# Masks of two batches on GpSimd, first rows prepared tile by tile, one weight's scale and one batch's statistics moved later

**Profile.** One profiled execution on the slowest core, in us unless ns is written; L12 is line 12 of the kernel. 1 busy time (PEld: TensorE's weight loads), 2 busy tenths in 40 slices (PEclk: granted clock), 3 DMA queues, 4 the chain that ended last, 5 costly groups with the idle time before them and its releaser, 6 DMA issues. The chain is left out here.

```text
span 925.6 us, 14163 instructions
## 1 busy us (share of the span) xinstructions
PE 795.3 (86%) x4799; PEld 390.3 (42%) x4799; DVE 797.2 (86%) x1226; ACT 696.8 (75%) x1168; POOL 318.8 (34%) x511
## 2 busy tenths in 40 slices
PE   7303288779999999998889999999999999999857
PEld 3102155556766666765633333333333333333234
DVE  5899887888999999999677888888888888999877
ACT  3889987666877877877737777777777777777766
POOL 6153300101534343343345333333333333334414
PEclk9755599999999999999988999999999999999979
DMA  9505040000011011011951222163307320400018
GB/s 314 196 1 182 0 182 1 1 1 1 1 36 35 1 36 35 1 35 42 124 77 36 44 44 45 39 95 44 45 2 133 44 40 6 90 2 2 1 23 171
DMA packets 49239, 51.12 MB, mean 55 GB/s; under 512 B 7568, under 2 KB 38544, under 8 KB 48656
## 3 DMA queue, kind: packets, MB, share of 16 engines
q1 hardware_dynamic: 44224, 46.42, 22.6%
q0 software_dynamic: 4944, 3.81, 2.5%
HBM read 34.34 MB, written 15.47 MB: 54 GB/s over the span
## 5 line engine op out<-in xcount | busy, mean ns | idle before, releaser
L1530 DVE TENSOR_REDUCE mem<-ps 128x2 f32<-128x1024 f32 x256 | 305.4, 1221 | 51.9 <-PE ps L950 47.8
L680 ACT ACTIVATE mem<-ps 128x512 f32<-128x512 f32 x512 | 281.1, 612 | 90.1 <-PE ps L929 86.9
L929 PE MATMUL ps<-mem 99*128 99x512 bf16 x512 | 179.6, 385 | 4.6 <-ACT mem L680 0.6
L950 PE MATMUL ps<-mem 96*128 96x512 bf16 x512 | 155.7, 385 | 5.0 <-DVE mem L1530 4.6
L970 PE MATMUL ps<-mem 128*32 128x512 f32 x1024 | 136.2, 605 | 0.0
L929 PEld LDWEIGHTS ps<-mem 99*128 99x128 bf16 x512 | 48.9, 97 | 170.4 <-ACT mem L680 110.6
L1449 DVE TENSOR_TENSOR mem<-mem 128x1024 f32<-128x1024 f32 x64 | 78.3, 1224 | 0.0
L1448 DVE TENSOR_TENSOR mem<-mem 128x1024 f32<-128x1024 f32 x64 | 77.9, 1218 | 0.4
L899 PE MATMUL ps<-mem 128*128 128x128 f32 x512 | 72.9, 286 | 5.2 <-ACT mem L631 5.1
L888 PE MATMUL ps<-mem 128*128 128x512 bf16 x256 | 65.7, 379 | 6.1 <-DVE mem L1508 6.1
L883 PE MATMUL ps<-mem 128*128 128x512 bf16 x256 | 65.8, 379 | 3.6 <-ACT mem L626 3.5
(11 more groups left out here) (236 smaller groups left out, 1362.8 us busy)
## 6 DMA issues: line engine op xcount, KB each, us to landing
mem<-q_parts SPq DMA_DIRECT2D x96, 128.0 KB, 4.3
q_parts<-mem SPq DMA_DIRECT2D x24, 256.0 KB, 3.1
mem<-in_x SPq DMA_DIRECT2D x4, 1024.0 KB, 9.2
mem<-in_L_ffn_w_gate SPq DMA_DIRECT2D x4, 1024.0 KB, 14.5
mem<-in_L_ffn_w_up SPq DMA_DIRECT2D x4, 1024.0 KB, 6.7
mem<-in_L_ffn_w_down SPq DMA_DIRECT2D x4, 1024.0 KB, 6.8
out<-mem SPq DMA_DIRECT2D x15, 256.0 KB, 2.8
out<-mem POOLq DMA_DIRECT2D x13, 256.0 KB, 3.9
```

The costliest lines, as they stand in the source:

```text
L680: act.activation(PT[:, g % 2 * TB + n // G, n % G, :], ST[:, BANKS[n], :], ACT.Exp, scale=HD ** -0.5).then_inc(e_ok, 1)
L929: pe.matmul(ST[:, BANKS[n], :], KS[0:ROWS, d, k, t * P:(t + 1) * P], QS[0:ROWS, d, G * k + j, :], start=True, stop=True).then_inc(st_ps, 1)
L950: ins = pe.matmul(SM[half(u, c)][:, h, :], QS[0:KROWS, d, G * k + 2 * (c % 2) + h, t * P:(t + 1) * P], KS[0:KROWS, d, k, :], start=True, s ...
L1530: v.tensor_reduce(MX[:, g % 2, 2 * (c % 2):2 * (c % 2) + 2, c // 2:c // 2 + 1], SM[half(u, c)], AX.X, ALU.max, negate=True).then_inc(mx_ok, 1)
```

**Old kernel.**

| what | value |
| --- | --- |
| time, median of 3 runs | 927.66 us (927.27 to 928.22) |
| the profiled execution's own time | 927.73 us |
| its span | 925.6 us |
| mean granted TensorE clock | 0.938 |
| busy TensorE, VectorE, ScalarE, GpSimd | 795.3, 797.2, 696.8, 318.8 us |

**Reference program.**

```python
sim = heads(ctx @ Wq.T) @ heads(ctx @ Wk.T)                    # 4 x 512 x 512, one matrix for a batch
mask = sim >= (153rd largest of the row)
A = sigmoid(sim) * mask
x = x_norm * (1 - g) + g * 0.5 * (A + A.T) + x                 # learned graph
n = layernorm(x)                                               # row mean, row variance
xq = round(n * 128 / max|n| of the row)                        # per-row scale
gate, up = xq @ ternary(w_gate).T, xq @ ternary(w_up).T        # ternary: scale is mean |w|
x = x + bitlinear(fwht(silu(gate) * up), ternary(w_down))      # again a scale per row
x = x + attention(layernorm(x), ctx, ctx)                      # 32 query heads of 16
x = x + fp8_matmul(layernorm(x), weight)
```

**Patch.** GpSimd masks batches 2 and 3, each tile with a compare and a multiply, where VectorE did it with one operation a tile. The four tiles of batch 0 are each added, measured and sent to ScalarE by themselves. VectorE evacuates two chunks of the second weight and ScalarE six, where each did four. VectorE takes one quarter of the third weight's magnitudes, and that weight's scale, rounding and signs come some steps later. The statistics of batch 1 move into step 0, those of batch 3 into steps 4 to 7, and its deviations and scales into steps 8 to 10.

```diff
--- before.py
+++ after.py
@@ -219,7 +219,7 @@
     def by_scalar(k):
-        return k < NW + 4 or k >= 2 * NW
+        return k not in (NW + 1, NW + 2)
     const, gam_ld, wqk_ld, late = (sem(n) for n in ("identity_loaded", "gamma_loaded", "wqk_loaded", "hadamard_fp8_weight_loaded"))
     cset = sem("ones_set")
...
@@ -247,6 +248,8 @@
     def zt(t):
         return Z0 if t == 0 else ZT
+
+    SHARE = {1: (0, 1, 2), 2: (3, 4, 5), 3: (6, 7)}
     def sum_bank(i):
...
@@ -520,11 +525,15 @@
                     act.activation(TH[:, i, :], SIM[:, i, :], ACT.Tanh, scale=0.5).then_inc(th, 1)
             def deviations(b):
-                act.wait_ge(gm_ok, b + 1)
-                if b:
-                    act.wait_ge(xr_ok, b)
+                act.wait_ge(gm_ok, b)
+                act.wait_ge(xr_ok, b)
                 for i in range(b * TB, (b + 1) * TB):
                     act.activation(XH[:, i % TB, :], m["X"][:, i, :], ACT.Abs, bias=nmean[:, i:i + 1]).then_inc(xh_ok, 1)
+
+            def first_deviations(few):
+                for t in few:
+                    act.wait_ge(first_mean, t + 1)
+                    act.activation(XH[:, t, :], m["X"][:, t, :], ACT.Abs, bias=nmean[:, t:t + 1]).then_inc(xh_ok, 1)
             def evacuate(n, few):
                 for at in few:
@@ -565,34 +574,34 @@
             act.wait_ge(ws_ok, 2)
             ternary(1, (0, 1))
             ternary(1, (2, 3))
-            evacuate(1, range(4))
-            act.wait_ge(ab, 1)
-            deviations(0)
-            magnitudes(2, (0, 1))
+            first_deviations(range(3))
+            evacuate(1, (0,))
+            first_deviations((3,))
+            evacuate(1, range(3, NW))
             def between(i, c):
-                if (i, c) == (0, 0):
-                    magnitudes(2, (2, 3))
-                elif (i, c) == (0, 1):
+                if (i, c) in ((0, 0), (0, 1)):
+                    magnitudes(2, (c + 1,))
+                elif (i, c) == (0, 2):
+                    magnitudes(2, (3,))
+                elif (i, c) == (0, 3):
                     deviations(1)
-                elif (i, c) == (0, 2):
+                elif (i, c) == (1, 0):
                     act.wait_ge(ws_ok, 3)
                     weight_rounded(2, (0,))
-                elif (i, c) == (0, 3):
-                    weight_rounded(2, (1,))
-                elif (i, c) == (1, 0):
-                    weight_rounded(2, (2, 3))
                 elif (i, c) == (1, 1):
-                    weight_signs((0, 1))
+                    weight_rounded(2, (1, 2))
                 elif (i, c) == (1, 2):
+                    weight_rounded(2, (3,))
+                    weight_signs((0,))
+                elif (i, c) == (1, 3):
+                    weight_signs((1,))
+                    deviations(2)
+                elif (i, c) == (2, 0):
                     weight_signs((2, 3))
-                elif (i, c) == (1, 3):
-                    deviations(2)
                 elif i == 2:
-                    if c == 2:
-                        deviations(3)
-                    evacuate(2, (2 * c, 2 * c + 1))
+                    evacuate(2, SHARE[c])
             def quantise(k, c):
...
@@ -656,7 +667,18 @@
                         act.activation(XNT, TC.rearrange("p (a b) -> p a b", a=KT), ACT.Copy).then_inc(nt_ok, 1)
                     if i < 4:
                         between(i, c)
-            act.wait_ge(c_ok, 1)
+                    if (i, c) in LATE:
+                        late_deviation(LATE[i, c])
+
+            LATE = {(8, 0): 0, (8, 1): 1, (8, 2): 2, (9, 0): 3}
+
+            def late_deviation(t):
+
+                act.wait_ge(gm_ok, B - 1)
+                if t == 3:
+                    act.wait_ge(xr_ok, B)
+                act.activation(XH[:, t % 3, :], m["X"][:, 3 * TB + t, :], ACT.Abs, bias=nm3[:, t:t + 1]).then_inc(xh_ok, 1)
+
             steps(tile_step)
             act.wait_ge(ys_ok, NT)
             quantise(NT - 1, 0)
@@ -737,6 +759,8 @@
                 if n:
                     evacuated(pe, n * NW - 4)
                 pe.wait_ge(act_sum, n + 1)
+                if n == 2:
+                    pe.wait_ge(vec_sum, 1)
                 pe.matmul(ps[:, 4, 0:4], m["ONES"], PART[:, n, :], start=True, stop=True).then_inc(sum_ps, 1)
             def turned(n, few):
@@ -761,7 +785,10 @@
                     ins.then_inc(trn, 1)
             def graph(b, few=range(TB)):
-                pe.wait_ge(ab, TB * (b + 1))
+                if b < 2:
+                    pe.wait_ge(ab, TB * (b + 1))
+                else:
+                    pe.wait_ge(ab_pool, TB * (b - 1))
                 for t in few:
                     i = b * TB + t
                     if i >= 4:
@@ -902,13 +929,14 @@
                         normal_turned(i - 4)
                     if i == NT + 1:
                         rows(0, 0, 0, c)
-                    if (i, c) == (0, 1):
+                    for t in {(0, 0): (8,), (0, 2): (9,), (0, 3): (10,), (1, 0): (11,), (1, 1): (12,), (1, 2): (13,), (1, 3): (14, 15)}.get((i, c), ()):
+                        graph(t // TB, (t % TB,))
+                    if (i, c) == (0, 3):
                         total(2)
-                    for t in {(0, 1): (8,), (0, 3): (9,), (1, 0): (10,), (1, 1): (11,), (1, 2): (12, 13), (1, 3): (14, 15)}.get((i, c), ()):
-                        graph(t // TB, (t % TB,))
-                    if i == 2:
-                        turned(2, (2 * c, 2 * c + 1))
+                    if i == 2 and c:
+                        turned(2, SHARE[c])
                     if (i, c) == (3, 1):
+                        pe.wait_ge(c_ok, 1)
                         evacuated(pe, 3 * NW - 2)
                         for q in range(IT):
                             ins = pe.matmul(Dn, ONESB, m["WDT"][:, q, :], start=q == 0, stop=q == IT - 1)
...
@@ -1088,7 +1115,23 @@
                                    ALU.mult, ALU.add).then_inc(thf, 1)
-            pool.wait_ge(ab, NT)
+            def masked(b):
+                for i in range(b * TB, (b + 1) * TB):
+                    pool.tensor_scalar(SIM[:, i, :], SIM[:, i, :], cbits[:, i:i + 1], None, ALU.is_ge)
+                    pool.drain()
+                    pool.tensor_tensor(SIM[:, i, :], SIM[:, i, :], TH[:, i, :], ALU.mult).then_inc(ab_pool, 1)
+
+            def rows_rstd(n, few):
+                pool.wait_ge(gv_ok, n + 3)
+                pool.tensor_tensor(rstd[:, few], var[:, few], m["NHALF"][:, few], ALU.pow).then_inc(gr_ok, 1)
+
+            pool.wait_ge(ab, 1)
+            pool.drain()
+            masked(2)
+            rows_rstd(0, slice(0, TB))
+            masked(3)
+            pool.drain()
+            pool.wait_ge(ab, 2 * TB)
             pool.memset(TOP, LOW + QB - 1)
             pool.memset(ONESB, 1.0)
             pool.memset(PICK, 0.0)
...
@@ -1129,6 +1170,9 @@
                 if down:
                     spread(i - 4)
                     parts(i - 4)
+                if i == 8:
+                    pool.wait_ge(gv_ok, 5)
+                    pool.tensor_tensor(rs3, var3, m["NHALF"][:, 0:TB], ALU.pow).then_inc(gr_ok, 1)
                 if i == 4:
                     for piece, value in ((m["KS"][KROWS:ROWS, :, :, :], 1.0), (m["ZR"], 0.0),
                                          (m["V"][:, :, :, :, HD:HD + 1], 1.0), (m["V"][:, :, :, :, HD + 1:VW], 0.0)):
@@ -1377,8 +1421,8 @@
                     v.bn_aggr(mv[:, i, :], st[:, i, :])
                 v.drain()
                 v.tensor_scalar(nmean[:, b * TB:(b + 1) * TB], mv[:, b * TB:(b + 1) * TB, 0], -1.0, None, ALU.mult).then_inc(gm_ok, 1)
-                if b in (0, B - 1):
-                    few = slice(0, TB) if b == 0 else slice(TB, NT)
+                if b == 2:
+                    few = slice(TB, 3 * TB)
                     v.tensor_scalar(var[:, few], mv[:, few, 1], EPS, None, ALU.add).then_inc(gv_ok, 1)
             def deviation(b):
@@ -1403,41 +1447,58 @@
             def between(i, c):
-                if (i, c) == (0, 2):
+                if (i, c) == (0, 0):
+                    add_rows((2 * TB - 1,))
+                elif (i, c) == (0, 1):
+                    add_rows((8,))
+                    row_stats(1)
+                elif (i, c) == (0, 3):
+                    add_rows((9,))
+                elif (i, c) == (1, 0):
                     weight_scale(2)
                     deviation(1)
-                elif (i, c) == (0, 3):
-                    add_rows((8,))
-                elif (i, c) == (1, 0):
-                    add_rows((9,))
+                    add_rows((10,))
                 elif (i, c) == (1, 1):
-                    add_rows((10,))
+                    add_rows((11,))
                 elif (i, c) == (1, 2):
-                    add_rows((11,))
+                    add_rows((12,))
                     row_stats(2)
-                    add_rows((12,))
                 elif (i, c) == (1, 3):
                     add_rows((13, 14, 15))
```

(84 more changed lines are left out.)

**Outcome.** About level: a run takes 0.46% more time than it did.

The changed kernel takes 933.17 us (median of 10 runs, 928.95 to 934.55); the kernel before, run beside it, takes 929.29 us (926.93 to 931.73). The ratio is 1.0046, 95% interval 1.0030 to 1.0063: slower, by about 4.3 us. The profiled executions lie 6.7 us apart (spans 925.6 and 932.3), because the one of before was 1.6 us under its median and the one of after 0.9 over. A single profile therefore places time to about 2 or 3 us, except where a stretch repeats in several kernels.

The account below looks back on a forecast made before the run. VectorE was taken to set most of the order until tile 3, TensorE the settled tiles. First product 5 + tiles 0 and 1 1.5 + tile 2 3.5 - late work 2 = 8 us, from 927.7 to 919.7, range 915.5 to 924.5.

Parts of the forecast that it names:

- tiles 0 and 1: Tiles 0 and 1, after the first product: the better spread of work gives about 1.5 us more.
- The late work: Last batch's statistics, reductions and scale operations, about 7 us, in seven TensorE-bound tiles with 1.1 us slack each: costs 2 us.
- Tile 2: Tile 2 loses a block of statistics and a reduction, 2.47 + 2.27 us; TensorE's 18.07 of 24 allows some 3.5.
- The first product: VectorE's first multiplication of a chunk of tile 0, at 137.46 us before: expected about 5 us earlier.
- TensorE's sums: At the start, first batch's rows can't start before these sums, still at the lower clock; not all 5.3 us returns.
- GpSimd's masks off the critical path: At the start, GpSimd masks two batches, 10 us each, ready near 118 and 134; TensorE wants the fourth past 140.
- The way to slower that was named: Late work not hidden (7 us), reductions waiting for ScalarE, tile-by-tile chain bringing only 4: 930.7 us; slower 0.04.

**Why the prediction was wrong.**

The change was forecast at 919.7 us, 8 us faster; it measured slower, ratio 1.0046 (1.0030 to 1.0063). The main cause is the last batch's statistics, put into steps 4 to 10: steps 3 to 10 (from tile 0's scale to tile 8's on VectorE) take 154.31 us in place of 144.28, 10.0 us more, where 2 were forecast. With those statistics put back alone, steps 3 to 10 took 145.21 us, and every kernel that had them late took 153.5 to 154.3. In the profiles this is 8.0 of about 14.6 us between forecast and outcome; the start of the stage (3.2 us) and tiles 0 and 1 (2.8 us) make up nearly all the rest. What the move gave back in step 2 stands against it (below): as a whole it cost the change about 2.4 of its 4.3 us, with an uncertainty of about as much.

- **The late work was priced at 2 us, since VectorE had 1.1 us of slack in each settled step. This is the step that failed.** (Settled steps are those from step 4 on, with nothing put in between.) The 1.1 us was the difference between the busy time (15.86) and the length (17.00) of a stretch. Little of it is free time: 0.49 us is one gap in that stretch that the steps around it don't have, and the rest is short gaps of 0.07 to 0.14 us. In the step of 17.60 us from tile 5's scale to tile 6's the gaps come to 0.96 us, and a single wait is longer than 0.2 us (0.25). TensorE busy for 17 of 17 us did not bound it either: with one 0.60 us reduction added to VectorE in each of steps 4 to 15 of the kernel before, the steps grew by 0.94 us (18.54 in place of 17.60), and the kernel by about 9.6 us (ratio 1.0103, 1.0064 to 1.0142). A step grew by more than the reduction because it also pushed a 1.22 us add into GpSimd's work, where it took 1.63. In the changed kernel, steps 4 to 6, with one tile's statistics more on VectorE (0.69 and 0.18 us), grew by 0.8 us each, and step 8, with two maxima and three deviations, by 2.55.
- **Tile 2 was to give 3.5 us.** It gave 3.4, but the agreement is luck, of two errors. Taking the statistics out gave 8.1 us in the kernel before (25.02 to 16.92, from the first product of step 2 to tile 0's scale in step 3): 5.3 us of VectorE's own work, and a 2.74 us wait of VectorE for a silu, which stood behind the deviations on ScalarE. TensorE's 18.07 busy us of 24, which were to allow only 3.5, were no bound. And the third weight's later signs and evacuations, for which there was no term, took back 4.8 us: with that weight handled as before in the changed kernel, the stretch fell from 21.67 to 16.91. So the late place costs 9 to 10 us and returns 7 to 8: alone, in the kernel before, it measured 0.9981 (0.9960 to 1.0002), and taking it out of the change improved the ratio from 1.0046 to 1.0021. It loses about 2.4 us there, and the rest of the loss is in what follows.
- **The first product was to come 5 us earlier.** It came 1.8 us earlier (135.68 in place of 137.46). Of the 5.3 us that eight masks fewer save VectorE, 1.8 went because the other eight, beside GpSimd, took 0.90 us each instead of 0.67: the settling of the first batch, the short operations behind its statistics, began 3.4 us earlier (125.38 in place of 128.76). From there to the second batch's adds it took 5.0 us (to 130.41) instead of 2.3, so 0.6 us was left. The remaining 1.2 came behind it, where one reduction took the place of the second batch's statistics and of one of its adds. The prediction had no term for VectorE held up while GpSimd works. It had one for TensorE's sums, and there the changed kernel lost nothing: the profile shows no wait of VectorE from 106.99 to 135.68. The masks on GpSimd and the rows tile by tile bring nothing together: with the new order of steps 0 to 2 (the third weight later, the second batch's statistics in step 0) and the late statistics, but all masks on VectorE and the first rows together, the first product came at 135.14. Either of the two without the other loses: with all masks back on VectorE in the changed kernel it came at 137.48, and with masks on GpSimd and late statistics only at 140.78, against 136.92 with the late statistics alone, as VectorE then waited 4.3 us for TensorE's sums. The Trainium skill, page "SBUF — State Buffer", section "Who interferes with whom", says that VectorE and GpSimd share one pair of ports, that an instruction of VectorE with two inputs in SBUF contends with a GpSimd instruction that reads SBUF, that a scaling in a mode of two ports contends too and whichever engine issued first blocks the other, and that a reduction never contends. The trace agrees: the settling's first multiply of four elements started at 125.38 and ended at 126.43, when GpSimd's multiply ended (126.41), while three maxima just ahead of it took 1.86 us, 0.62 each, beside GpSimd.
- **Tiles 0 and 1 were to give 1.5 us.** They cost 1.3 (40.31 to 38.97): the second batch's maximum and the weight's scale moved from step 0 into step 1, whose length VectorE sets, and TensorE then waited 5.0 us for VectorE's add of row tile 13 before the last graph sum. Step 0 got 1.9 us shorter and step 1 3.2 us longer.
- **GpSimd's masks off the critical path: held in the deadlines, not in the price.** A compare took 1.56 us (2.50 beside the masks of VectorE), a multiply 1.28; they were forecast at 1.0 and 1.4. The third batch was masked at 121.25, forecast near 118, and the fourth at 135.47, forecast near 134.
- **The way to slower that was named** (late work not hidden, 7 us, the start bringing only 4, 930.7 us) had the direction, with too small a price (10.0 us measured), and only part of the mechanism. It expected each reduction to wait for ScalarE and to hold the products behind it. The four late maxima show no wait; the products waited for a silu behind the late deviations (0.51 and 0.76 us in step 8), and steps 4 to 6 lost their time with no new work on ScalarE at all.

Open: the costs of the parts do not add up in the times. The new order of steps 0 to 2 added 0.9 points of the ratio to the kernel with late statistics alone, and taking it out of the change altered nothing (1.0049 to 1.0046), with intervals of about 0.2 points each way. Executions of one kernel differ by up to 9.6 us here (the kernel before, 924.61 to 934.21 in 25 runs).

**What to carry to other kernels.**

Read slack from the timeline, as the waits that an engine really has in one period, and not as its length less its busy time; an engine that is busy for 93% with only short gaps can be the one that sets the pace, as VectorE did here, even beside one that shows 100%. Read it in several periods, since one can hold a wait that the others don't have. Before work moves out of a filling stage into a settled one, add a dummy instruction of its size to the settled stage and time that: here it would have told that the settled steps had no room. It would not have told the sign of the whole, since the filling stage gave 8.1 us back. And work given to GpSimd next to VectorE has a second price, on VectorE: here 1.8 us on eight masks and 2.8 us on the settling behind them.

**What the runs showed of the hardware.**

Instructions of VectorE that do not depend on GpSimd's are stretched while it works: a multiply of 128x4 from 0.16 to 1.05 us, a scaling of 128x512 from 0.55 to 1.34, a masking from 0.67 to 0.90; a compare on GpSimd goes from 1.56 to 2.50. A wait of TensorE was also followed by a lower clock: in the changed kernel TensorE stood 4.98 us before its last graph sum, and that sum's first two matmuls took 2.05 us at a granted clock of 0.50 (168.5 to 172 us), its lower level, where the ones before took 1.02 at 1.00:

```profile
161.62 1.02 PE L796 MATMUL ps<-mem 128*128 128x512 f32 x2
...
168.51 2.05 PE L796 MATMUL ps<-mem 128*128 128x512 f32 x2 [4.98 <-DVE mem L1413]
```

The granted clock from 170 to 180 us was 0.77 in this kernel and 1.00 before.
